# The last query tile of a sixteen-head causal attention, issued two steps at a time

### What is the reference?

```python
q = rope(proj(wq, bq)); k = rope(proj(wk, bk)); v = proj(wv, bv)   # 16 heads of 64
score = jnp.einsum('bhqd,bhkd->bhqk', q, k) / math.sqrt(HEAD_DIM)
score = jnp.where(causal[None, None], score, -jnp.inf)
attn = jax.nn.softmax(score, axis=-1)
out = jnp.einsum('bhqk,bhkd->bhqd', attn, v)
out = out.transpose(0, 2, 1, 3).reshape(B, S, DIM)
return jnp.einsum('bsd,ed->bse', out, wo) + bo
```

### What was edited?

PAIRED goes from 192 to 320, so that the last tile too is issued in twos: on TensorE scores i+2 and i+3, then items, then values and sums of i and i+1, then items. ScalarE issues two exponentials and then the items of the two steps before; VectorE both masks and then both steps' items. The loops for single steps go.

```diff
-PAIRED = 192
+PAIRED = 320
...
         for i in range(0, PAIRED, 2):
-            self.pe_score(steps, i + 2)
-            self.pe_score(steps, i + 3)
+            if i + 2 < n:
+                self.pe_score(steps, i + 2)
+                self.pe_score(steps, i + 3)
             for it in todo[i]:
                 self.pe_item(it)
             self.pe_values(steps, i)
             self.pe_values(steps, i + 1)
             for it in todo[i + 1]:
                 self.pe_item(it)
-        for i in range(PAIRED, n):
-            if i + 2 < n:
-                self.pe_score(steps, i + 2)
-            late = i > PAIRED and steps[i - 1][2] == 0
-            if i > PAIRED and not late:
-                self.pe_values(steps, i - 1)
-            for it in todo[i]:
-                self.pe_item(it)
-            if late:
-                self.pe_values(steps, i - 1)
-        self.pe_values(steps, n - 1)
...
-        for i in range(PAIRED, n):
-            self.act_exp(steps, i)
-            for it in todo[i - 1] if i > PAIRED else todo[i - 2] + todo[i - 1]:
-                self.act_item(it)
-            if i >= 3 and steps[i - 2][2] == 0:
-                self.act_pair(steps[i - 3][0], steps[i - 3][1], i - 3)
...
-        for i in range(PAIRED, n):
-            kb = steps[i][2]
-            self.dve_mask(steps, i)
-            if i and kb == 0:
-                self.dve_free(i - 1)
-            for it in todo[i]:
-                self.dve_item(it)
-            if i >= 3 and steps[i - 2][2] == 0:
-                self.dve_pair(steps[i - 3][0], steps[i - 3][1])
```

### Where does the old version spend its time?

One profiled execution on the slowest core, in us unless ns is written; L12 is line 12 of the kernel. 1 busy time (PEld: TensorE's weight loads), 2 busy tenths in 40 slices (PEclk: granted clock), 3 DMA queues, 4 the chain that ended last, 5 costly groups with the idle time before them and its releaser, 6 DMA issues.

```text
span 2496.2 us, 34504 instructions; the slowest of 8 cores (2470.9 to 2496.2 us)
## 1 busy us (share of the span) xinstructions
PE 2300.7 (92%) x11510; PEld 973.6 (39%) x11510; DVE 1524.8 (61%) x2380; ACT 1284.9 (51%) x1947; POOL 40.8 (2%) x65
## 2 busy tenths in 40 slices
PE   5888899899899999999999988898999989999999
PEld 1333344444444434444444322332332234444444
DVE  4588666787657778485756566464432265757583
ACT  4866444432565564262535134667888854435260
POOL 1001000000000000000000000000000000000000
PEclk9999999999999999999999999999999999999999
DMA  9565823657300012001120420200020040000000
GB/s 224 127 186 198 137 89 92 193 178 198 58 1 1 1 68 73 20 14 37 32 66 3 106 68 1 91 21 35 1 102 1 1 135 1 34 1 34 1 35 34
DMA packets 83962, 168.42 MB, mean 67 GB/s; under 512 B 5200, under 2 KB 32080, under 8 KB 83792
## 3 DMA queue, kind: packets, MB, share of 16 engines
q1 hardware_dynamic: 59472, 123.02, 15.2%
q0 software_dynamic: 24320, 43.19, 9.2%
HBM read 165.34 MB, written 27.26 MB: 77 GB/s over the span
## 4 chain that ended last, share of the span: by engine, by line
PE 74%; DVE 7%; ACT 7%; DMA 6%; issue 5%; ACTq 0%; DVEq 0%; POOL 0%; SPq 0%; POOLq 0%
PE ps L1321 18%; PE ps L1295 17%; PE ps L619 5%; PE ps L488 5%; PE ps L1550 4%; PE ps L1721 3%; PE ps L1705 3%; PE ps L1585 2%; PE ps L1727 2%; PE ps L1006 2%; PE ps L1547 2%; ACT p L1783 2%; PE ps L1050 2%; PE ps L631 1%; PE ps L333 1%
## 5 line engine op out<-in xcount | busy, mean ns | idle before, releaser
L1321 PE MATMUL ps<-h,wpr 128*128 128x512 bf16 x2048 | 449.6, 381 | 0.0
L1783 ACT ACTIVATE p<-ps,neg 128x1024 bf16<-128x1024 f32 (+1 forms) x320 | 295.2, 983 | 95.3 <-PE ps L1705 95.0
L1321 PEld LDWEIGHTS ps<-h,wpr 128*128 128x128 fp8e4 x2048 | 200.9, 98 | 246.2 <-issue 8.1
L1295 PE MATMUL ps<-u,wfcB 128*128 128x512 bf16 x1024 | 224.2, 381 | 5.2 <-ACT h L1344 5.2
L1295 PE MATMUL ps<-u,wfcA 128*128 128x512 bf16 x1024 | 225.2, 381 | 2.5 <-DMA wfcA<-wfcq 2.5
L1344 ACT ACTIVATE h<-ps 128x512 bf16<-128x512 f32 x256 | 152.3, 595 | 115.1 <-PE ps L1295 103.3
L1429 DVE SCALAR_TENSOR_TENSOR ft<-fmean,negc,ps 128x512 f32<-128x512 f32 x64 | 47.8, 747 | 251.1 <-PE ps L1321 227.0
L1388 DVE TENSOR_TENSOR acc<-acc,h 128x512 f32<-128x512 f32 x248 | 171.1, 690 | 29.2 <-ACT h L1344 9.6
L619 PE MATMUL ps<-h,cn 128*128 128x512 bf16 x768 | 174.6, 382 | 14.5 <-ACT h L692 13.8
L1393 DVE TENSOR_TENSOR acc<-acc,hsq 128x512 f32<-128x512 f32 x248 | 171.1, 690 | 0.3 <-issue 0.3
L1347 ACT ACTIVATE hsq<-h 128x512 bf16<-128x512 bf16 x256 | 161.4, 631 | 14.0 <-DVE acc L1393 6.0
(11 more groups left out here) (266 smaller groups left out, 3152.7 us busy)
## 6 DMA issues: line engine op xcount, KB each, us to landing
qaA<-wprT SPq DMA_DIRECT2D x32, 512.0 KB, 6.8
qaD<-wfcT POOLq DMA_DIRECT2D x32, 512.0 KB, 8.4
qs<-wfcT SPq DMA_DIRECT2D x32, 512.0 KB, 5.2
qs<-wprT SPq DMA_DIRECT2D x32, 512.0 KB, 5.1
x<-xs_a SPq DMA_DIRECT2D x7, 2048.0 KB, 9.3
x<-xT SPq DMA_DIRECT2D x4, 2048.0 KB, 16.8
wpr<-wprq SPq DMA_DIRECT2D x2, 4096.0 KB, 15.1
xs_a<-x SPq DMA_DIRECT2D x4, 2048.0 KB, 7.3
```

The lines of the kernel that those rows point to most:

```text
L1295: i = T.matmul(self.bank(self.fbank(call, t, m)), self.wfc(m)[:, c, :], sb["u"][:, t % 2, c, :], start=(c == 0), stop=(c == 7))
L1321: i = T.matmul(self.bank(self.fbank(call, t, 32 + m)), sb["wpr"][:, c, m * 128:m * 128 + 128], self.hx(c), start=(c == 0), stop=(c == 31))
L1783: S.activation(sb["p1"][:, i % 4, :, c0:], src[:, :, c0:], AF.Exp, bias=sb["neg1"][:, t, p:p + 1], scale=0.125).then_inc(*s["p1"].up(i))
```

### How fast was the old version?

| | |
|---|---|
| median of 3 runs | 2493.77 us (2492.79 to 2591.01) |
| profiled execution | 2497.24 us, span 2496.2 us |
| PE busy | 2300.7 us (92%) |
| DVE busy | 1524.8 us (61%) |
| ACT busy | 1284.9 us (51%) |
| exponentials, L1783 | 320, 295.2 us busy, 95.3 us idle before them |
| scores, L1705 | 640, 102.1 us busy |
| values, L1721 | 640, 118.2 us busy |
| sums, L1727 | 640, 111.5 us busy |

### What was predicted before the run?

ScalarE's exponentials were taken to set the pace in the last tile, with TensorE slack. Items 9 us and norm 2 us, diagonal even, made roughly +11 us, of which +8 was booked: 2502 us, range 2490 to 2511.

### Did it help?

About level: a run takes 0.25% more time than it did.

| | before | after |
|---|---|---|
| median, 11 runs each | 2497.03 us | 2501.28 us |
| ratio, 95% interval | | 1.0025 (1.0015 to 1.0035) |
| exponentials: busy, idle before them (slowest core) | 295.2, 95.3 us | 294.5, 107.3 us |

A forecast was written before the change was run, and what follows sets the result against it.

The forecast's parts named there:

- 9 us for the items: Last tile, output-projection items between paired steps: three per head pair lose 0.37 us more, over eight head pairs 9 us.
- 2 for the norm: Next stage's layer norm in the last steps: TensorE waits on squares made a pair later, no score in hand, about 2 us.
- an item leaves ScalarE idle for 0.9 us where it was 0.53: Last tile: an item adds 0.97 us to a pair's 1.95 us look-ahead, so ScalarE idles about 0.9 us, not 0.53.
- three of four items in each head pair lose 0.37 us more: Last tile's eight head pairs: one of four items is hidden beside the division; three lose 0.37 us more each.
- The diagonal steps I take as even: Short diagonal steps of the last tile, where TensorE's saving does count: no net gain or loss.
- The term put at nothing: Start of a head pair: the item beside the division's ScalarE work is hidden; no gain or loss was counted.
- The saving in switches: TensorE, last tile: two steps cost about 1.5 us instead of 1.74, 15 us over the tile, but off the path.
- look-ahead: Last tile: next pair's first score follows this pair's values, sums and items; 1.95 us against 2.04 us of covering exponentials.

### Why was the prediction right in its time and wrong in its parts?

The time held: 2502 us was forecast and 2501.28 measured, slower by 8 us forecast and by about 6.2 measured (ratio 1.0025, 1.0015 to 1.0035). Two of the terms behind it were mis-sized, in opposite directions, and the sum hides it: 9 us for the items and 2 for the norm were forecast, 1.9 were measured in the seven head pairs with the items and 5.4 from the norm's head pair on. So the time came out partly by luck.

- **The main cause.** Most of the loss is at the norm of the next stage, whose pieces stand between the last steps. Paired order changed what each engine does around them. Of 7.1 us lost by the trace between the tile's first exponential and the end, about 2 lie in the last head pair and 3.4 behind it, though it is 16 of 128 steps. With only that head pair in twos the kernel is slower by 0.18% (0.06 to 0.3) and these stages lose 5.8 us. With all but that one in twos the whole kernel shows no loss (ratio 0.9989, 0.9969 to 1.001), while its stages lose 3.1 us: 1.9 in the seven head pairs, and 1.7 behind the last exponential less 0.4 won in the last head pair. Those 1.7 us come with a lower clock, not with late masks: on the two cores whose clock fell later the stretch takes 488.7 and 489.1 us, as before.
- **What the norm costs: forecast 2 us, measured 5.4 with the clock that fell.** The forecast saw that no score is in hand when ScalarE has made the squares. That is right, and as long as the clock holds the wait has the size of the forecast's term: ScalarE waits while TensorE first ends the norm's sums and the values of two steps, 2.20 us on two cores of the kernel with only the last head pair in twos, whose clock stayed at 1.00. There the last head pair takes 24.6 us, 0.5 over before, as single steps had short waits of their own. But the squares leave TensorE idle in two gaps of 1.33 and 1.83 us, and in the changed kernel its clock fell on all eight cores: the wait is 3.42 to 3.70 us and the last head pair takes 25.8 to 26.1 us. The forecast had no term for that. With the sums moved behind the values the wait is 1.22 us and the last head pair takes 23.6 us.
- **It also missed VectorE.** The norm's 2.3 us multiplication now begins only as the last exponentials do, and the last four masks queue behind it. The last mask begins 1.98 us after the last exponential (0.12 before) and TensorE idles 3.64 us ahead of the last values. Its granted clock is then 0.52 over six microseconds, mostly the lower level of 1.2 GHz, and the output projection of the last tile begins 7.6 to 8.1 us after the last exponential instead of 4.8 to 5.2. With the multiplication alone moved behind the last division, the stretch behind the last exponential takes 489.1 us instead of 492.3 (488.9 before the change). Part of these 3.2 us is the clock, which with the masks on time is low for 3 or 7 us instead of 10 or more; with masks on time and a low clock of 10 us (the six cores of the kernel with all but the last head pair in twos) the stretch takes 490.6. The Trainium skill, PSUM — Partial Sum Buffer, Engine vs sequencer instructions, says that the queues of ScalarE and VectorE are strictly first in, first out; the trace agrees, as the masks' exponentials had ended at 2009.26 us and the masks began at 2010.63, with the end of the multiplication.
- **What the items cost: forecast 9 us.** Items are the groups of four output-projection matmuls between the steps. The step "an item leaves ScalarE idle for 0.9 us where it was 0.53" was right: the rows show 0.96. The step that failed is "three of four items in each head pair lose 0.37 us more": it took the price of an item amid full steps for 24 of them. In the seven head pairs measured, only 11 of 31 stand in the middle steps where it holds, and those steps lose 4.7 us (11 x 0.43). Taken over all 31, by leaving the items out of both forms, one costs 0.58 us paired and 0.55 us single, 0.9 us in all.
- **"The diagonal steps I take as even"** failed too: with the change of heads they lose 2.7 us in the seven head pairs. In four of the seven changes of heads, waits of 0.90 (one 0.81) and 0.40 us ahead of a head's last exponential and the next head's first became one of 1.70.
- **The term put at nothing** is the start of a head pair, its first seven steps. There pairs win 5.5 us, which gives back most of the two losses: the waits for VectorE's copy of the sums, 1.8 us in all, are gone, and items beside ScalarE's work for the division leave it idle for at most 0.17 us instead of 0.53 to 0.62. Over the whole stage score waits grew by 5.0 us, the 1.8 us went away, and the stage grew by 1.9 us. The missing 1.3 us fit the fewer breaks in ScalarE's stream (24 waits for 38), as instructions that follow without a wait overlap by 0.1 us in the trace: exponentials of 1.11 us begin 1.02 us apart.
- **The saving in switches** exists and lies off the path in the full steps, as forecast: four score matmuls take 0.54 us where two take 0.33 alone. The Trainium skill, TensorEngine Tiling (Array Packing), Key Properties, says that changing the tiling mode drains TensorE; this fits, as the second two matmuls add only 0.21 us.
- **What stays open.** Without items the seven paired head pairs are still 1.0 us longer than single ones (120.4 against 119.4, on the six cores whose clock stayed high). The wait ahead of the first exponential of a head is 0.71 to 0.89 us paired and 0.40 to 0.56 single, and two exponentials in each head start 0.1 us late. Why was not tested. It is also open why the clock falls with the last exponential once the first seven head pairs are in twos, on some cores and not on others.

### What carries over to other kernels?

When steps are grouped, the work of other stages that stands between them moves too, on every engine by a different amount: follow each such piece to the next instruction behind it in its queue. A long VectorE operation of the next stage belongs behind the last short ones that TensorE waits for (2.3 us misplaced cost 3.2 us here, the lower clock that followed included). If an engine off the path gets faster by grouping and pays in look-ahead, expect nothing from the first and count the second item by item, with the places where the old order waited too; and try the last stretch by itself, where the regular stages end. Compare the granted clock of a stretch before its wait is put down to the order of instructions: of 3.4 us of one wait here, 1.2 were the clock.

### What did the runs show of the hardware?

Idle time of TensorE cost more than itself. Before the change, TensorE idled 3.6 us for the division of the last head and its granted clock was 0.52 for the next 3 us, in which the output projection of the last tile starts. After it, an idle time of 3.64 us came first, the clock was 0.52 for the next 6 us, with the idle time for the division in it, and 0.62 for the 6 us behind. The output projection took 15.3 to 16.4 us on the eight cores instead of 15.3 to 15.7. The Trainium skill, TensorE: Matmul & The Clock Gate, Part 1, has TensorE's clock at half rate when it was idle and at full rate when busy; the two levels and the order of idling and falling agree with these rows. The place of the low stretch varied by core in one and the same kernel. With the last head pair in single steps and the others in twos, six cores fell with the last exponential and two only 4 to 5 us later, 1.5 to 1.9 us of kernel time apart. With only the last head pair in twos, six cores fell ahead of the last exponential and two did not, 1.1 to 1.5 us apart in that head pair.
